# Token mixer, attention block and expert network on one core: constants loaded late, selection and experts in one program block, TensorE fed during the search

## The chip, the cores and the metric

The kernel runs on one core of a Trainium2 chip. The metric is device time in microseconds for one execution. Engines are called by their short names in the rows: PE is TensorE, DVE is VectorE, ACT is ScalarE, POOL is GpSimd, SP is SyncE, which here only issues DMAs.

## What is computed

Three layers run one after the other on 16 sequences of 512 tokens with 128 channels. The first mixes two 64-channel halves with four small attentions, the second is an attention block with two-layer projections, and the third is an expert network in which each of 8 experts picks its own 1024 tokens out of all 8192:

```python
h = _L0_tok_ref(x, w1, ..., w12, alpha, gamma)
h = h + _L0_attn_ref(_layernorm(h), We1, be1, We2, be2, Wk1, bk1, Wk2, bk2)
h = h + _L0_ffn_ref(_layernorm(h), Wr, W1, b1, W2, b2)

def _L0_ffn_ref(x, Wr, W1, b1, W2, b2):          # x flattened to 8192 x 128
    probs = jax.nn.softmax(x_flat @ Wr, axis=0)  # over the tokens, 8 experts
    vals, idx = jax.lax.top_k(probs.T, C)        # C = 1024 tokens for each expert
    selected = x_flat[idx]
    h = gelu(einsum('ecd,edf->ecf', selected, W1) + b1)
    out_e = einsum('ecf,efd->ecd', h, W2) + b2
    output = zeros.at[idx].add(vals[..., None] * out_e)
```

## The kernel before

The program has three blocks; at the end of a block all engines meet.

**First block: the mixer and the attention block.** It is software-pipelined over the 16 sequences. For each engine a table, `ORDER_TEXT`, gives the steps of one turn with an offset: `AUG@2` in turn i is the step AUG of sequence i+2, `STORE_ROW@-2` the step STORE_ROW of sequence i-2. SP's turn is STORE_ROW@-2, LOAD_X@3, STORE_H@-1, AUG@2, where AUG copies row maxima into `q_st` (L491), STORE_H writes the sum so far to `out` (L499) and STORE_ROW writes `row`, the normalised tokens with their router logits, to `table_scratch` (L527). There is one buffer `row`, so DVE's step M_XN2 (L827, `row<-h,mv,rstd`) of sequence m waits until the store of sequence m-1 has landed. In DVE's order M_KT and M_QT follow it, in PE's order M_ROW (L929, transposes of `row`) stands ahead of M_E, M_S1, PV and all the rest of the turn. In this kernel the function `load_later_parts` (L501) is called ahead of STORE_ROW of sequence 0. It issues 15 DMAs that the later blocks need: six constants, `iota` (1 MB), and weights and biases of experts 0 and 1.

**Second block: the selection.** The threshold of each expert is found by a search of 15 steps (L1385 to L1425, L1491 to L1495). In each, DVE counts with two operations and ACT with one how many of a row's 512 values pass three candidates, PE sums the counts over the rows of an expert in one matmul (L1494, 128x128 by 128x3), and DVE makes the next candidates. PE waits for the counts; DVE waits for the sums. Then each chosen token gets its place in the list by two scans, and PE turns the places by four transposes (L1506).

**The lists.** The token numbers of an expert are put in order of place by matmuls on one-hot matrices. `digits` (L1448) splits a place into a high and a low part; `low_hots` and `high_hots` compare them with `iota`. The experts are in groups, 0, then 1 and 2, then 3 and 4, and so on. `list_sums` (L1287) does 64 small matmuls for a group, the first 32 of which need the first half of `hot_hi`, and `list_out` (L1301) copies the result to `idx`. The second block makes the list of group 0; the one-hots `hot_hi` of group 1, its sums and its list stand at the start of the third block.

**Third block: the experts.** There are 16 tiles of 512 tokens, two for each expert. For tile n POOL issues 4 indirect DMAs that fetch rows by `idx` (gather, L1567) and later 4 that add the result to `out` (scatter, L1575). PE transposes the gathered rows (`turn`, L1682), multiplies by W1 (`hidden`, L1693) and W2 (`output`, L1703); ACT does the gelu; DVE copies `gT` and makes `y` (L1641, L1648). POOL's order is gathers 0 to 3, then for each n: at even n the wait until the scatters of n-2 and n-1 have landed (two tiles of one expert have no token in common, tiles of different experts can), scatter(n), gather(n+5); gather(4) follows scatter(0).

Of the kernel before, what the change touches and what calls it, by code (L numbers as in the profile page):

```python
# [27 lines left out]
ALU = mybir.AluOpType  # L28
# [3 lines left out]
B, L, C = 16, 512, 64  # L32
D = C // 8
P = 128
NC = L // P
# [20 lines left out]
MAX_ROW = 61  # L56
# [89 lines left out]
def build(nc, A, out):  # L146
# [4 lines left out]
    with ctx:  # L151
# [297 lines left out]
        def _(sp):  # L449
# [37 lines left out]
            def aug(t, k):  # L487

                sp.wait_ge(nmT_ok, after("NM_CP", t))
                sp.sem_inc(sp_waits, 1)  # L490
                sp.dma_start(q_st[MAX_ROW:MAX_ROW + 6, :, :]  # L491
                             .rearrange("r p (c q) -> r (p c) q", q=P),
                             nm_T[:, :]).then_inc(aug_in, 16)

            def store_h(m, k):
                sp.wait_ge(h2_ok, after("M_H2", m) * NC)
                sp.sem_inc(sp_waits, 1)
                dst = out[bass.ds(m, 1), :, :].rearrange("a (c p) n -> p (a c) n", p=P)
                sp.dma_start(dst, h2[:, :, :]).then_inc(h2_out, 16)  # L499

# [11 lines left out]

            def store_row(m, k):
                if isinstance(m, int) and m == 0:
                    load_later_parts()
                if isinstance(m, int) and m == B - 1:

                    sp.wait_ge(lgT_out, 16 * (B - 1))
                    for j in range(NC):
                        sp.dma_start(lgs[0:(B - 1) * E, j * P:(j + 1) * P],  # L520
                                     lg_d[0:B - 1, j, 0:E, :]).then_inc(sel_in, 16)
                sp.wait_ge(xn2_ok, after("M_XN2", m) * NC)
                sp.sem_inc(sp_waits, 1)
                sp.wait_ge(rowlg_ok, after("M_LGT_CP", m))
                sp.sem_inc(sp_waits, 1)
# [739 lines left out]

        def high_hots(dve, g):

            if g >= 2:
                dve.wait_ge(idx_ps, g - 1)
            for half in range(2):  # L1270
                at = slice(half * CB // 2, (half + 1) * CB // 2)
                for i, e in enumerate(GROUPS[g]):
                    nc.vector.tensor_tensor(  # L1273
                        hot_hi[g % 2][:, i, :, at], iota[:, :, at],
                        one_column(hi_b, e, HI, at), ALU.is_equal).then_inc(hot_ok, 1)
# [43 lines left out]
        second_block = ExitStack()  # L1319
        block = second_block.enter_context(nc.Block())  # L1320

        @block.sync
        def _(sp):

            sp.wait_ge(h2_out, 16 * B)
            sp.wait_ge(row_out, 16 * B)

        @block.gpsimd
        def _(pool):
# [4 lines left out]
        @block.scalar  # L1334
        def _(act):
# [13 lines left out]
        @block.vector  # L1349
        def _(dve):  # L1350
# [97 lines left out]
            def digits(src, part, experts):  # L1448

                n0 = [0]  # L1450
# [4 lines left out]
                es = slice(experts.start, experts.stop)  # L1455
                dst = placeT[:, part]
                done(nc.vector.tensor_scalar(dst, src, -1.0, None, ALU.add))
                first = 5 * (experts.start > 0)
# [11 lines left out]
            digits(placed[:, 0, :], slice(0, CB), range(0, 1))  # L1470
            low_hots(dve, 0)
            high_hots(dve, 0)
            digits(placed[:, 1:E, :], slice(CB, L), range(1, E))
            low_hots(dve, 1)
            list_out(dve, 0)

        @block.tensor
        def _(pe):
# [12 lines left out]
            for i in range(N_STEPS):  # L1491
                pe.wait_ge(count_ok, 2 * i + 2)
                pe.wait_ge(sign_ok, i + 1)
                nc.tensor.matmul(m_ps[0][:, 0:3], group[:, :], count[:, :], start=True, stop=True)\  # L1494
                    .then_inc(sums_ok, 1)  # L1495
            pe.wait_ge(rank_st, 3)
# [6 lines left out]
                             start=False, stop=True).then_inc(offs_ps, 1)  # L1503
            pe.wait_ge(place_ok, 5)
# [36 lines left out]
        third_block = ExitStack()  # L1541
        block = third_block.enter_context(nc.Block())
# [13 lines left out]
        def _(pool):  # L1556
# [26 lines left out]

            for n in range(4):
                gather(n)
            for n in range(TILES):
# [10 lines left out]
                if n + 5 < TILES:  # L1597
                    gather(n + 5)

        @block.scalar  # L1600
        def _(act):
# [10 lines left out]

            for n in range(TILES):
# [14 lines left out]
        def _(dve):  # L1628
# [24 lines left out]
            high_hots(dve, 1)  # L1653
# [19 lines left out]
        def _(pe):  # L1673
# [35 lines left out]
            list_sums(pe, 1)  # L1709
# [12 lines left out]
        third_block.close()  # L1722
# [41 lines left out]
```

## Time and profile before

| | us |
|---|---|
| median of 3 timed runs | 939.32 (939.07 to 940.18) |
| profiled execution | 935.88, of which the span of the trace is 933.8 |
| PE busy | 771.4 (83% of the span) |
| POOL busy | 513.2 (55%) |
| DVE busy | 573.3 (61%) |
| first block | up to about 646 |
| search, places and list of group 0 | 646 to 712 |
| experts | 712 to 933.8 |

The share of busy time is an average over stages with different limits, so each stage is read by itself: who waits for whom there, and which chain ends last. The granted clock is the share of full speed that TensorE got: 1.0 is 2.4 GHz and 0.5 is 1.2 GHz.

### The profile page before, as it was taken

The page shows a single profiled execution, that of the slowest core. Times are in us where ns is not written, and L with a number is a line of the kernel's source. Part 1 is how long each engine was busy: PE and PEld are TensorE (multiplying, and loading weights), DVE is VectorE, ACT ScalarE, POOL GpSimd, SP SyncE. Part 2 cuts the span into 40 slices and gives each one's busy share as a digit, 9 for nine tenths or more (in the row PEclk, how much of TensorE's full clock was granted, in tenths as well). Part 3 has the DMA queues.
Part 4 walks back from the last instruction along what each step waited for, and adds up shares of the span by engine and source line. Part 5 has one row for each costly group of instructions (what it writes and reads, how often), then busy time and mean ns, then how long its engine had stood idle before and what let it go on. Part 6 is the DMA issues. An engine that isn't in the chain of part 4 may idle for free. (4 is left out here: it accounts for less than half of the span.)

```text
span 933.8 us, 14662 instructions
## 1 busy us (share of the span) xinstructions
PE 771.4 (83%) x4432; PEld 441.0 (47%) x4432; DVE 573.3 (61%) x1285; ACT 472.1 (51%) x787; POOL 513.2 (55%) x377
## 2 busy tenths in 40 slices
PE   4489998999999999999999999973226999998750
PEld 1134553554544545545535534552126677765540
DVE  4366885887888787878878878543776533322110
ACT  3546755657667567567477475431221532352330
POOL 2547547357466475484583575300003678888875
PEclk9699999999999999999999999976555877899785
DMA  1000022100100100101101100001000244344332
GB/s 49 12 12 12 1 83 71 39 24 16 39 22 15 38 17 21 38 0 38 38 0 38 40 12 28 16 27 34 0 0 21 37 73 66 68 69 94 43 33 27
DMA packets 48410, 30.62 MB, mean 33 GB/s; under 512 B 10348, under 2 KB 43884, under 8 KB 48236
## 3 DMA queue, kind: packets, MB, share of 16 engines
q1 hardware_dynamic: 37100, 21.37, 8.3%
q0 software_dynamic: 11264, 8.66, 6.9%
q8 instruction: 25, 0.41, 0.2%
q14 instruction: 21, 0.17, 0.1%
HBM read 15.98 MB, written 13.83 MB: 32 GB/s over the span
## 5 line engine op out<-in xcount | busy, mean ns | idle before, releaser
L765 DVE TENSOR_REDUCE nmax<-scores 128x2 f32<-128x1024 f32 x128 | 151.4, 1218 | 19.3 <-PE scores L1035 17.8
L677 ACT ACTIVATE pT<-scores 128x1024 f32<-128x1024 f32 x128 | 129.7, 1037 | 62.3 <-PE scores L1052 61.1
L584 POOL TENSOR_TENSOR p_sum<-p_sum,pT 128x1024 f32<-128x1024 f32 x64 | 150.9, 2358 | 6.4 <-POOL p_sum L584 5.7
L1575 POOL DMA_INDIRECT out<-y,idx x64 | 103.9, 1623 | 26.9 <-issue 18.3
L592 POOL TENSOR_SCALAR rstd<-var 128x4 f32<-128x4 f32 x32 | 6.2, 193 | 192.4 <-DVE var L822 192.4
L1567 POOL DMA_INDIRECT g_sb<-table_scratch,idx x64 | 63.9, 999 | 87.1 <-issue 85.0
L575 POOL TENSOR_TENSOR p_sum<-pT 128x1024 f32<-128x1024 f32 x32 | 75.3, 2352 | 57.2 <-ACT pT L677 56.0
L1617 ACT ACTIVATE hT<-scores,b 128x512 f32<-128x512 f32 x64 | 43.3, 687 | 99.3 <-PE scores L1693 99.3
L1703 PE MATMUL tmisc<-w,hT 128*128 128x128 f32 x512 | 65.5, 290 | 14.3 <-ACT hT L1617 14.3
L1703 PEld LDWEIGHTS tmisc<-w,hT 128*128 128x128 f32 x512 | 62.4, 203 | 18.8 <-ACT hT L1617 18.8
L827 DVE TENSOR_SCALAR row<-h,mv,rstd 128x128 f32<-128x128 f32 x64 | 50.7, 851 | 30.1 <-POOL rstd L595 18.6
L1693 PE MATMUL scores<-gT,w 128*128 128x512 f32 x128 | 65.9, 663 | 1.2 <-DVE gT L1633 1.2
L1142 PE MATMUL tmisc<-e_sb,p2T 128*128 128x128 f32 x512 | 62.9, 283 | 0.8 <-ACT p2T L723 0.8
L1142 PEld LDWEIGHTS tmisc<-e_sb,p2T 128*128 128x128 f32 x512 | 60.0, 197 | 2.1 <-issue 1.1
L1077 PE MATMUL tmisc<-pT,v_sb 128*64 128x512 f32 x256 | 60.4, 615 | 0.0
L1052 PE MATMUL scores<-q_st,k_st 64*128 64x512 bf16 x256 | 51.1, 400 | 10.6 <-DMA q_st<-nm_T 5.1
L1077 PE MATMUL mmisc<-pT,v_sb 128*64 128x512 f32 x256 | 58.5, 599 | 0.0
L1096 PE MATMUL mmisc<-xnT,w_in 128*128 128x512 f32 x96 | 51.0, 642 | 8.2 <-ACT xnT L693 8.2
L1035 PE MATMUL scores<-k_st,q_st 64*128 64x512 bf16 x256 | 46.3, 401 | 12.2 <-POOL q_st L562 9.3
L562 POOL TENSOR_TENSOR k_st<-rest,part 128x512 bf16<-128x512 f32 x32 | 36.4, 1157 | 29.0 <-PE scores L1052 18.8
L716 ACT ACTIVATE probs<-mmisc,nmax 128x512 f32<-128x512 f32 x48 | 32.9, 687 | 35.0 <-DVE nmax L875 35.0
L1052 PEld LDWEIGHTS scores<-q_st,k_st 64*128 64x128 bf16 x256 | 12.8, 95 | 79.0 <-issue 59.3
(188 smaller groups left out, 1543.3 us busy)
## 6 DMA issues: line engine op xcount, KB each, us to landing
table_scratch<-row SPq DMA_DIRECT2D x16, 272.0 KB, 2.4
xT<-in_x SPq DMA_DIRECT2D x16, 256.0 KB, 2.7
out<-h SPq DMA_DIRECT2D x16, 256.0 KB, 2.7
w<-in_w SPq DMA_DIRECT2D x16, 256.0 KB, 3.5
iota_sb<-in_iota SPq DMA_DIRECT2D x1, 1024.0 KB
g_sb<-table_scratch,idx POOLq DMA_INDIRECT x64, 2.5
out<-y,idx POOLq DMA_INDIRECT x64, 3.3
logits_scratch<-lgT SPq DMA_DIRECT2D x15, 64.0 KB, 2.0
```

The source lines that it names most:

```text
L575: nc.gpsimd.tensor_tensor(p_sum[:, 2 * p:2 * p + 2, :], pT[:, 0, 2 * p:2 * p + 2, :], pT[:, 1, 2 * p:2 * p + 2, :], ALU.add).then_inc(sum_ ...
L584: nc.gpsimd.tensor_tensor(p_sum[:, 2 * p:2 * p + 2, :], p_sum[:, 2 * p:2 * p + 2, :], pT[:, kc, 2 * p:2 * p + 2, :], ALU.add).then_inc(sum ...
L677: nc.scalar.activation(pT[:, kc, 2 * p:2 * p + 2, :], s_ps[BANKS["P2", k][0] - 4][:, :, :], ACT.Exp, scale=SC_T).then_inc(p_ok, 1)
L765: nc.vector.tensor_reduce(nmax[:, at:at + 2], s_ps[BANKS["P1", k][0] - 4][:, :, :], AX.X, ALU.max, negate=True).then_inc(max_ok, 1)
L1052: last = nc.tensor.matmul(ps[:, h, :], k_st[r, int(p == h), kc * P:(kc + 1) * P], q_st[r, p, :], start=True, stop=True)
L1077: last = nc.tensor.matmul(ps[h * C:(h + 1) * C, :], v_sb[:, kc, a, :], pT[:, kc, a, :], start=kc == 0, stop=kc == NC - 1)
L1096: nc.tensor.matmul(ps[:, :], w_in[:, j * P:(j + 1) * P], xnT[:, :], start=True, stop=True).then_inc(one_full, 1)
L1142: last = nc.tensor.matmul(ps[:, q * DM:(q + 1) * DM], p2T[:, kc, q * P:(q + 1) * P], e_sb[:, kc, :], start=kc == 0, stop=kc == NC - 1)
L1567: nc.gpsimd.indirect_dma_start(out=g_sb[:, n % NB, j, :], out_offset=None, in_=tab_d[:, :], in_offset=bass.IndirectOffsetOnAxis(ap=idx[:, ...
L1575: nc.gpsimd.indirect_dma_start(out=out_rows, out_offset=bass.IndirectOffsetOnAxis(ap=idx[:, n // NT, n % NT, j:j + 1], axis=0), in_=y[n % ...
L1693: nc.tensor.matmul(s_ps[f // 2][:, f % 2, :], w1[s][:, f * P:(f + 1) * P], gT[u][:, :], start=True, stop=True).then_inc(f_full, 1)
L1703: last = nc.tensor.matmul(t_ps[u][:, j * P:(j + 1) * P], hT[u][:, f, j * P:(j + 1) * P], w2[s][:, f, :], start=f == 0, stop=f == NF - 1)
```

## The change

- `load_later_parts` is called after AUG of sequence 15 (turn 13), and no longer ahead of STORE_ROW of sequence 0 (turn 2). The 15 DMAs themselves are the same.
- The second and the third block are one. The memory of the selection is no longer given back before the expert buffers are placed. POOL waits by itself for the stores of `row` (before the gathers) and of `h` (before the scatters).
- `keep_warm(n)` issues n matmuls of the identity with 256 columns of ones into `tmisc`, whose result nobody reads: 2 ahead of each of the first two counts' matmuls, 3 ahead of each of the other 13, 3 ahead of the rank matmuls, 2 ahead of the transposes and 5 behind them.
- `digits` is done for expert 0, for experts 1 and 2, and for experts 3 to 7, where it was for 0 and for 1 to 7. The first half of `hot_hi` of group 1 stands ahead of `list_out(0)` and the second half behind it, and PE's sums of group 1 follow those of group 0 at once.
- The gather of the last tile stands behind scatter(11), where it was behind scatter(10).

```diff
             def aug(t, k):
...
+                if isinstance(t, int) and t == B - 1:
+                    load_later_parts()
...
             def store_row(m, k):
-                if isinstance(m, int) and m == 0:
-                    load_later_parts()
...
+        def high_half(dve, g, half):
+
+            if g >= 2 and half == 0:
+                dve.wait_ge(idx_ps, g - 1)
+            at = slice(half * CB // 2, (half + 1) * CB // 2)
+            for i, e in enumerate(GROUPS[g]):
+                nc.vector.tensor_tensor(
+                    hot_hi[g % 2][:, i, :, at], iota[:, :, at],
+                    one_column(hi_b, e, HI, at), ALU.is_equal).then_inc(hot_ok, 1)
...
-            digits(placed[:, 0, :], slice(0, CB), range(0, 1))
+            digits(range(0, 1))
             low_hots(dve, 0)
             high_hots(dve, 0)
-            digits(placed[:, 1:E, :], slice(CB, L), range(1, E))
+            digits(range(1, 3))
             low_hots(dve, 1)
+            high_half(dve, 1, 0)
             list_out(dve, 0)
-
-        @block.tensor
-        def _(pe):
+            high_half(dve, 1, 1)
+            digits(range(3, E))
+
+        def select_pe(pe):
+            def keep_warm(n, width=L // 2):
+
+                for _ in range(n):
+                    nc.tensor.matmul(t_ps[0][:, 0:width], ident[:, :], ones[:, 0:width],
+                                     start=True, stop=True)
+
...
             for i in range(N_STEPS):
+                keep_warm(2 if i < 2 else 3)
                 pe.wait_ge(count_ok, 2 * i + 2)
                 pe.wait_ge(sign_ok, i + 1)
...
+            keep_warm(3)
             pe.wait_ge(rank_st, 3)
...
+            keep_warm(2)
             pe.wait_ge(place_ok, 5)
...
+            keep_warm(5)
 
             list_sums(pe, 0)
-
-        second_block.close()
...
-        own.pop().close()
-        own.append(own[0])
+            list_sums(pe, 1)
...
+            select_pool(pool)
+            pool.wait_ge(row_out, 16 * B)
             for n in range(4):
                 gather(n)
+            pool.wait_ge(h2_out, 16 * B)
...
-                if n + 5 < TILES:
+                if n + 5 < TILES - 1:
                     gather(n + 5)
+                if n == TILES - 5:
+                    gather(TILES - 1)
```

On SP, around turn 2, the loads stood between AUG of sequence 3 and STORE_ROW of sequence 0. Before:

```order
L499 DMA out<-h 128x4x128
L491 DMA q_st<-nm_T 6x8x128
L507 DMA group_sb<-in_group 128x128
L507 DMA before_sb<-in_before 128x128
...
L440 DMA b_1<-in_b 128x128
L527 DMA table_scratch<-row 128x4x136
L535 DMA logits_scratch<-lgT 128x128
L482 DMA xT<-in_x 128x512
```

After the change they stand on SP between AUG of sequence 15 and STORE_ROW of sequence 12:

```order
L513 DMA out<-h 128x4x128
L503 DMA q_st<-nm_T 6x8x128
L493 DMA group_sb<-in_group 128x128
L493 DMA before_sb<-in_before 128x128
...
L440 DMA b_1<-in_b 128x128
L527 DMA table_scratch<-row 128x4x136
L535 DMA logits_scratch<-lgT 128x128
L513 DMA out<-h 128x4x128
```

In both places a store of `row` is directly behind them.

On DVE, from the one-hots of group 0 to the first copy of gathered rows, before:

```order
L1273 TENSOR_TENSOR hot_hi<-iota_sb,hi_b 128x64x32 x2
L1457 TENSOR_SCALAR placeT<-mmisc 128x448
L1460 TENSOR_SCALAR lo_i<-placeT 128x448
L1461 TENSOR_SCALAR hi_i<-placeT 128x448
L1465 CAST lo_b<-lo_i 128x448
L1465 CAST hi_b<-hi_i 128x448
L1258 TENSOR_TENSOR hot_lo<-iota_sb,lo_b 128x1024 x2
L1263 TENSOR_TENSOR hot_tok<-hot_lo,col_b 128x1024 x2
L1308 COPY idx_low<-scores 64x16
L1314 SCALAR_TENSOR_TENSOR idx<-scores,idx_low 64x8 x2
...
L1273 TENSOR_TENSOR hot_hi<-iota_sb,hi_b 128x64x32 x4
L1308 COPY idx_low<-scores 64x16 x2
```

and after:

```order
L1272 TENSOR_TENSOR hot_hi<-iota_sb,hi_b 128x64x32 x2
L1450 TENSOR_SCALAR placeT<-mmisc 128x128
...
L1258 TENSOR_TENSOR hot_lo<-iota_sb,lo_b 128x1024 x2
L1263 TENSOR_TENSOR hot_tok<-hot_lo,col_b 128x1024 x2
L1272 TENSOR_TENSOR hot_hi<-iota_sb,hi_b 128x64x32 x2
L1312 COPY idx_low<-scores 64x16
L1318 SCALAR_TENSOR_TENSOR idx<-scores,idx_low 64x8 x2
L1272 TENSOR_TENSOR hot_hi<-iota_sb,hi_b 128x64x32 x2
L1450 TENSOR_SCALAR placeT<-mmisc 128x320
...
L1312 COPY idx_low<-scores 64x16 x2
```

Half of the four `hot_hi` operations of group 1 moved ahead of the list of group 0, and most of `digits` behind it.

On POOL, the last gather (four DMAs) moved behind one more scatter. Before:

```order
L1567 DMA g_sb<-table_scratch,idx 128x136 x4
L1575 DMA out<-y,idx 8192x128 x4
L1567 DMA g_sb<-table_scratch,idx 128x136 x4
L1575 DMA out<-y,idx 8192x128 x20
```

and after:

```order
L1567 DMA g_sb<-table_scratch,idx 128x136 x4
L1575 DMA out<-y,idx 8192x128 x8
L1567 DMA g_sb<-table_scratch,idx 128x136 x4
L1575 DMA out<-y,idx 8192x128 x16
```

The 20 scatters behind the last gather were those of tiles 11 to 15; now they are those of tiles 12 to 15.

## Rows read from the trace of the kernel before

**Rows 1.** The page, its part on the chain that ended last, by line.

```profile
POOL out L1575 6%; PE scores L1693 3%; PE tmisc L1703 2%; POOL g_sb L1567 2%; PE mmisc L1294 2%; PE scores L1294 1%; DMA out<-y,idx 1%; ACT hT L1617 0%; DVE hot_hi L1273 0%; POOLq L1722 0%; DVE y L1648 0%; DVE y L1641 0%; DVE gT L1633 0%; DVE idx L1314 0%; DVE idx_low L1308 0%
```

**Rows 2.** Timeline, SP's DMA issues: start us, us, what was issued, first block.

```profile
131.00 0.76 SPq L491 DMA_DIRECT2D q_st<-nm_T  x1
...
143.61 0.38 SPq L527 DMA_DIRECT2D table_scratch<-row  x1
...
172.00 0.76 SPq L491 DMA_DIRECT2D q_st<-nm_T  x1
...
207.92 0.77 SPq L491 DMA_DIRECT2D q_st<-nm_T  x1
...
569.16 0.75 SPq L491 DMA_DIRECT2D q_st<-nm_T  x1
570.11 0.38 SPq L527 DMA_DIRECT2D table_scratch<-row  x1
```

**Rows 3.** Timeline, DVE and PE in turns 2 and 14; in brackets idle before, releaser.

```profile
147.16 2.04 DVE L827 TENSOR_SCALAR row<-h,mv,rstd 128x128 f32<-128x128 f32 x4 [6.57 <-DMA table_scratch<-row]
...
579.12 5.38 DVE L827 TENSOR_SCALAR row<-h,mv,rstd 128x128 f32<-128x128 f32 x4 [1.63 <-POOL rstd L595]
...
584.94 0.66 PE L929 MATMUL tmisc<-ident_sb,row 128*128 128x128 f32 x4
```

**Rows 4.** Stretches: length, busy us of PE, PEld, DVE, ACT, POOL, PEclk, DMA share, GB/s.

```profile
600.00:610.00 10.00, 7.07 (x56) 6.14 (x54) 7.10 (x32) 1.87 (x4) 1.84 (x4) 1.00 0.11 28
...
652.00:696.00 44.00, 9.15 (x32) 7.85 (x32) 34.24 (x143) 12.22 (x30) 0.00 (x0) 0.50 0.00 0
...
748.00:750.00 2.00, 2.00 (x16) 2.00 (x15) 0.00 (x0) 0.00 (x0) 1.39 (x3) 0.50 1.16 271
```

**Rows 5.** Timeline, one search step: PE's count matmul and DVE's reading of it.

```profile
665.14 0.59 PE L1494 MATMUL mmisc<-count,group_sb 128*128 128x3 f32 x2 [2.07 <-DVE flags L1389]
665.84 0.16 DVE L1404 SCALAR_TENSOR_TENSOR passed<-mmisc,search_sb 128x3 f32<-128x3 f32 x1 [0.61 <-PE mmisc L1494]
```

**Rows 6.** Timeline, PE: place transposes, hidden matmuls of tiles 0 and 1.

```profile
699.20 1.11 PE L1506 MATMUL mmisc<-ident_sb,place 128*128 128x128 f32 x4 [1.83 <-DVE place L1445]
...
726.19 5.65 PE L1693 MATMUL scores<-gT,w 128*128 128x512 f32 x8 [1.21 <-DVE gT L1633]
...
736.30 3.60 PE L1693 MATMUL scores<-gT,w 128*128 128x512 f32 x8
```

**Rows 7.** Timeline, the lists of groups 0, 1 and 2 on PE and DVE.

```profile
708.32 1.29 DVE L1263 TENSOR_TENSOR hot_tok<-hot_lo,col_b 128x1024 bf16<-128x1024 bf16 x2
711.22 0.17 DVE L1308 COPY idx_low<-scores 64x16 f32<-64x16 f32 x1 [1.60 <-PE scores L1294]
...
712.18 4.63 DVE L1273 TENSOR_TENSOR hot_hi<-iota_sb,hi_b 128x2048 bf16<-128x2048 bf16 x4 [0.41 <-PEq L1512]
...
714.68 9.45 PE L1294 MATMUL scores<-hot_tok,hot_hi 128*128 128x64 bf16 x64 [3.50 <-DVE hot_hi L1273]
...
744.35 9.44 PE L1294 MATMUL mmisc<-hot_tok,hot_hi 128*128 128x64 bf16 x64
```

**Rows 8.** Timeline, the POOL chain of the experts and its last tiles.

```profile
738.80 1.83 POOL L1575 DMA_INDIRECT out<-y,idx  x1 [2.99 <-DVE y L1648]
...
888.18 0.66 PE L1682 MATMUL mmisc<-ident_sb,g_sb 128*128 128x128 f32 x4 [1.80 <-DMA g_sb<-table_scratch,idx]
...
896.86 1.55 POOL L1575 DMA_INDIRECT out<-y,idx  x1 [2.70 <-DMA out<-y,idx]
...
908.08 0.69 DVE L1648 TENSOR_TENSOR y<-y,wt 128x512 f32<-128x512 f32 x1
...
914.06 1.55 POOL L1575 DMA_INDIRECT out<-y,idx  x1 [2.60 <-DMA out<-y,idx]
```

**Rows 9.** The page, mean of POOL's indirect DMA issues by line.

```profile
L1575 POOL DMA_INDIRECT out<-y,idx x64 | 103.9, 1623 | 26.9 <-issue 18.3
L1567 POOL DMA_INDIRECT g_sb<-table_scratch,idx x64 | 63.9, 999 | 87.1 <-issue 85.0
```

More of the change, by code:

```diff
@@ L485, in load_x @@
                     load_rest()
[L487 to L499, printed above, removed]
             def load_later_parts():
@@ L511, in load_later_parts, with aug, store_h @@
                     load_expert(sp, e, e)
+            def aug(t, k):
+                sp.wait_ge(nmT_ok, after("NM_CP", t))
+                sp.sem_inc(sp_waits, 1)
+                sp.dma_start(q_st[MAX_ROW:MAX_ROW + 6, :, :]
+                             .rearrange("r p (c q) -> r (p c) q", q=P),
+                             nm_T[:, :]).then_inc(aug_in, 16)
+                if isinstance(t, int) and t == B - 1:
+                    load_later_parts()
+            def store_h(m, k):
+                sp.wait_ge(h2_ok, after("M_H2", m) * NC)
+                sp.sem_inc(sp_waits, 1)
+                dst = out[bass.ds(m, 1), :, :].rearrange("a (c p) n -> p (a c) n", p=P)
+                sp.dma_start(dst, h2[:, :, :]).then_inc(h2_out, 16)
             def store_row(m, k):
-                if isinstance(m, int) and m == 0:
-                    load_later_parts()
                 if isinstance(m, int) and m == B - 1:
@@ L1264, in low_hots @@
                                         one_column(col_b, e, LO), ALU.mult).then_inc(hot_ok, 1)
+        def high_half(dve, g, half):
[6 more added lines that the diff above has]
+                    one_column(hi_b, e, HI, at), ALU.is_equal).then_inc(hot_ok, 1)
         def high_hots(dve, g):
-            if g >= 2:
-                dve.wait_ge(idx_ps, g - 1)
             for half in range(2):
[L1271 to L1275, printed above, removed]
+                high_half(dve, g, half)
         def row_hots(act, g):
@@ L1317, in list_out, with select_pool @@
                         op1=ALU.add).then_inc(idx_ok, 1)
[L1319 to L1329, printed above, removed]
+        def select_pool(pool):
             nc.gpsimd.memset(ones[:, :], 1.0).then_inc(ones_ok, 1)
@@ L1332, in _, with select_act @@
                 nc.gpsimd.memset(cur[h][:, :], 0.0).then_inc(ones_ok, 1)
-        @block.scalar
-        def _(act):
+        def select_act(act):
             act.wait_ge(sel_in, N_SEL)
@@ L1347, in _, with select_dve @@
             row_hots(act, 1)
-        @block.vector
-        def _(dve):
+        def select_dve(dve):
             steps = [0]
@@ L1446, in _, with digits @@
                 .then_inc(place_ok, 1)
-            def digits(src, part, experts):
-                n0 = [0]
+            digit_parts = [0]
+            def digits(experts):
                 def done(instruction):
                     instruction.then_inc(digits_st, 1)
-                es = slice(experts.start, experts.stop)
+                src = placed[:, experts.start:experts.stop, :]
+                part = slice(experts.start * CB, experts.stop * CB)
                 dst = placeT[:, part]
                 done(nc.vector.tensor_scalar(dst, src, -1.0, None, ALU.add))
-                first = 5 * (experts.start > 0)
+                first = 5 * digit_parts[0]
+                digit_parts[0] += 1
                 dve.wait_ge(digits_st, first + 1)
@@ L1539, in build @@
         Y_ST = 1
-        third_block = ExitStack()
-        block = third_block.enter_context(nc.Block())
+        second_block = ExitStack()
+        block = second_block.enter_context(nc.Block())
         out_rows = out.rearrange("b l n -> (b l) n")
@@ L1611, in weights @@
                     bias=nmx8[:, e:e + 1]).then_inc(we_ok, 1)
+            select_act(act)
             for n in range(TILES):
@@ L1651, in result @@
                     .to_broadcast([P, NC, DM]), ALU.mult).then_inc(y_ok, 1)
-            high_hots(dve, 1)
+            select_dve(dve)
             list_out(dve, 1)
@@ L1707, in output @@
                 last.then_inc(o_full, 1)
-            list_sums(pe, 1)
+            select_pe(pe)
             turn(0)
@@ L1720, in _ @@
                     list_sums(pe, LIST_AFTER[n])
-        third_block.close()
+        second_block.close()
 def layout(i):
```

## The prediction

> **What bounds the kernel now.** I read the page's chain by line first: it ends in POOL's scatters, L1575, and goes back through the expert matmuls and the list sums [rows 1]. So the end is set by POOL, and POOL's start by what comes before it. I then read SP's timeline in the first block, the stretches for the clock, and the timeline of the search, of the lists and of the last tiles. The reader is to see four things. In turn 2 something costs a whole turn about 5 us. In the search PE and DVE wait for each other, at a granted clock of 0.5. Ahead of the experts PE waits for one-hots. From the first scatter at 738.80 [rows 8] POOL never pauses by more than its 0.3 us between issues, but for two waits of 2.70 and 2.60 us [rows 8]. From there PE is ahead of POOL, so what starts POOL's first scatter sooner moves the end by as much.
>
> **Loads, the place they leave.** AUG is issued at 131.00, 172.00 and 207.92 [rows 2]: one turn takes 41.0 us, the next 35.9. The 15 loads hold SP from AUG to the store of `row` at 143.61, the store lands late, and DVE waits 6.57 us for the buffer, until 147.16 [rows 3]. Without them the turn should take 35.9 us: 5.1 us gained.
>
> **Loads, the place they come to.** Behind them there is again a store of `row`. AUG of sequence 15 is at 569.16 and the store at 570.11 [rows 2], 0.95 us later. With the loads between, the store comes 12.6 us behind AUG (143.61 less 131.00), and DVE may write `row` another 3.55 us later (147.16 less 143.61 [rows 2, 3]), so at AUG plus 16.2. In this trace DVE starts at 579.12 [rows 3], AUG plus 10.0. DVE starts 6.2 us later. Its four operations took 5.38 us here, while POOL was adding, and 2.04 us in turn 2 [rows 3]; they end at 584.50 now. If they take 2.0 to 2.6 us, they end at AUG plus 18.2 to 18.8, 2.9 to 3.5 us later than now; if 5.4, 6.2 us later. PE's transposes of `row` start at 584.94 [rows 3], hardly behind DVE, and all of PE's turn stands behind them, so the delay goes through to the end of the block. I take 3.2, because POOL's next sum waits for an ACT step that stands behind the transposes, so POOL is quieter there. PE's longer pause may also bring its clock down for a while; on the nearest price, 5.65 against 3.60 us for the same eight records [rows 6], that is 0 to 2 us, and I take 0.8. Cost: 4.0, bounds 2.9 to 8.2. **Net of the move: 5.1 less 4.0, a gain of 1.1**, bounds -3.1 and +2.2.
>
> Why DVE took 5.38 us is weighed once more with a page. The row shows four operations of 128x128 that took 5.38 us beside POOL and 2.04 us where POOL was idle part of the time [rows 3]. The Trainium skill, "Advanced Engine Details and Errata", VectorE Performance Modes, says that GpSimd and two-port VectorE instructions block each other at a shared port. By that rule the write of `row` in turn 14 is as long as POOL happens to be busy at its new time. That is the second rival below.
>
> **Search.** A step has DVE's two counts, PE's matmul (0.59 us), a DVE step that waited 0.61 us for it, and the new candidates [rows 5]; PE had been idle 2.07 us. The stretch ran at a clock of 0.50, with PE busy 9.15 of 44 us [rows 4]. PE's work is on the path, so a faster clock shortens it. What the count matmul takes at full clock no row shows. The nearest are four transposes: 1.11 us at the low clock [rows 6], 0.66 us at the high one [rows 3], 0.45 us saved over four. Bounds for the count matmul: 0.11 (one transpose) and 0.30 (half of 0.59); I take 0.2, since it has two weight loads. In the first three steps DVE has filler work to do and only the third gains, about 0.1. So 12 x 0.2 + 0.1 = 2.5, and 0.45 for the four place transposes: 2.95.
>
> What the added matmuls cost. Four hidden matmuls with 512 columns take 3.60 us at full clock [rows 6], 0.9 each, so one of 256 columns takes 0.45, and three take 1.3 us, well inside the pause of 2.07 us. At the low clock they take twice that, 1.7 us for two, which fits, and 2.6 for three, which doesn't: each such step is 0.5 us longer. The clock rose during the first hidden tile after about 4 us, which is why tile 0 took 5.65 us [rows 6], so it should be up by the third or fourth step. I charge half a step's excess, 0.25. **Gain of the search: 2.7.** Does the clock stay? With three matmuls PE works 1.3 + 0.4 us of some 2.45. In 600 to 610 it was busy 7.07 of 10 us with short pauses and stayed at 1.00 [rows 4], which speaks for it.
>
> The Trainium skill, "TensorE: Matmul & The Clock Gate", Why this matters for your kernels, asks for continuous work to get the full clock and for no long pauses to keep it. By it alone the pauses of the search are no reason for a low clock; the row with 2.07 us pauses at 0.50 differs [rows 4, 5], and by the row short work between short pauses isn't enough. If the page's condition on pauses were all that counts, the 2.7 would be had with far fewer matmuls; the sum stays as it is.
>
> **Lists.** The list of group 0 is ready at 711.22 [rows 7]. Then come the meeting of the engines (0.41 us), four `hot_hi` operations (4.63 us, PE starts after the first two), and PE's sums from 714.68, 9.45 us [rows 7]. After the change DVE has no more to do ahead of the first half than before: `hot_tok` ends at 709.61 with all of `digits` ahead of it [rows 7], and about 1 us sooner with 128 columns in place of 448. The first half, 2.3 us, is then done at 711.0, against 711.9 if the shorter `digits` saves nothing. PE ends group 0 at 711.2. So group 1 starts at 711.2 to 711.9 and not at 714.68: 2.8 to 3.5 us sooner. The second half is done at about 714.2, and PE needs it half way, at 715.9. **Gain 3.4**: the sums, the list, the copy of `gT` and the first hidden matmuls (726.19 [rows 6]) follow each other and move with it. POOL's eight first gathers start at about 712.6; all sixteen take some 21 us and are done about 1 us ahead of the first result, so the first scatter moves by 3.4 as well. The clock does nothing for these sums: group 2 took 9.44 us though it began at full clock, group 1 took 9.45 at the low one [rows 7], and the clock went to 0.50 in the course of group 2 [rows 4]. So the warm clock is lost again in the lists, and the first hidden tile is as cold as now.
>
> **Last gather.** The wait ahead of scatter(12), 2.70 us [rows 8], is for scatter(11) to land. A gather, 4 x (0.999 + 0.3) = 5.2 us [rows 9], or 4.8 as the last ones ran, now stands inside it. Of the 2.70, the 0.3 that POOL always pauses remains: **gain 2.4**. The gather itself ends 7.5 us later, so PE's transposes for tile 15 start at about 895.7 on this trace's clock and not at 888.18; the last `y` is made at 908.77 now [rows 8], so at about 916.3. Scatter(15) starts at 914.06 + 7.4 = 921.5 now [rows 8], 919.1 afterwards: it has 2.8 us to spare, less than a microsecond of which a colder clock could take. Nothing takes the place of that wait. The wait of 2.60 stays.
>
> **Sum.** 1.1 + 2.7 + 3.4 + 2.4 = 9.6 us. In the profiled execution, 935.88 us with a span of 933.8, that gives a span of 924.2. The median of the timed runs is 939.32, 3.4 us above the profiled one, and I take the same difference off it: 929.7.
>
> **Rivals.** (A) All goes as said: 929.7, chance 0.60. (B) The loads are paid back in full at their new place: DVE writes `row` beside a busy POOL in 5.4 us again, and the clock falls. For it: rows 3, with 5.38 us. Against: in turn 2 it took 2.04. Cost 8 instead of 4: 933.7, chance 0.14. (C) The clock goes up and down in the search: each low stretch makes a step 0.5 us longer, each high one 0.2 shorter, net nothing. For it: the work per step is little more than half of the step. 939.32 - 6.9 = 932.4, chance 0.15. (D) The delay at the new place is hidden, because the block runs out of work: 5.1 gained and nothing paid, 925.7. Against it: PE's transposes start 0.4 us behind DVE's last write. Chance 0.06. (E) The other side: the clock never rises in the search, since PE also waits there. Then 13 steps take 2.6 + 0.6 us of PE where PE had 2.66, 0.55 longer each, 7.2, and the five matmuls behind the transposes delay the list by 0.6: 7.8 lost and 2.7 not gained. 939.32 - 6.9 + 7.8 = 940.2, slower than before. It decides from about 0.5 us for each of the 13 steps. Against it: three such matmuls at the low clock fill PE wholly, and dense work brought the clock up in the first hidden tile [rows 6]. Chance 0.03. (F) The last gather comes too late and PE sets the end: 2.4 not gained, 932.1, chance 0.02; with 2.8 us to spare it is unlikely.
>
> **How the numbers follow.** The range takes A with its bounds and the most of B and C: 926.5 to 934.2. What is above is E and the worst of B, below it D. A measurement of this kernel can tell about 0.2%, 1.9 us, from no change. Faster by more than that: A, B, C, D and F, less the chance of two bad ends at once: 0.93. Within it: 0.05. Slower: 0.02.
>
> **What would show it.** AUG to AUG in turn 2 is 35.9 us. In turn 14 the store of `row` comes 12.6 us behind AUG, and DVE's write of `row` ends about 3 us later behind AUG than now. In the search the clock is 1.0 from the third or fourth step on, and a step takes 2.45 us and not 2.66; steps of 3.2 us mean that it is low. The sums of group 1 follow those of group 0 within 0.7 us and still take 9.4 us. The wait ahead of scatter(12) is 0.3 us, and the last `y` is ready before scatter(14) ends. The prediction is wrong if the turn-14 delay is much above 4 us, or if the search's steps get longer.

## The result, and the profile after

| | before | after |
|---|---|---|
| median of the timed runs, us | 939.20 (938.65 to 940.18, 4 runs) | 926.28 (925.15 to 926.59, 4 runs) |
| profiled execution, us | 935.88 | 926.04 |
| its span, us | 933.8 | 924.2 |
| granted clock, mean of the span | 0.895 | 0.922 |

The ratio is 0.9859, with a 95% interval of 0.9842 to 0.9876: 12.9 us faster, where 9.6 were forecast. The time lies 3.4 us below the predicted one and 0.2 us below the stated range, so the prediction missed. In a second comparison the same two kernels took 926.74 us (4 runs) and 937.74 (13 runs), a ratio of 0.9886 (0.9869 to 0.9904), 11.0 us apart.

The spans tell another story than the medians: 933.8 became 924.2, which is the predicted span to a tenth. That match is luck in part: of the terms behind it some came out higher in this pair of traces and others lower, as shown below. I go through the places in time order.

SP in turn 13, timeline: start, us, what was issued.

```profile
564.53 0.76 SPq L503 DMA_DIRECT2D q_st<-nm_T  x1
565.34 0.45 SPq L493 DMA_DIRECT2D group_sb<-in_group  x1
...
572.29 3.14 SPq L440 DMA_DIRECT2D b<-in_b  x2
575.63 0.38 SPq L527 DMA_DIRECT2D table_scratch<-row  x1
```

AUG of sequences 3 and 4 is now at 131.47 and 167.36, so turn 2 takes 35.89 us and not 41.0 [rows 2]. In turn 13 the store of `row` stands 11.1 us behind AUG. On DVE and PE:

```profile
142.69 3.33 DVE L827 TENSOR_SCALAR row<-h,mv,rstd 128x128 f32<-128x128 f32 x4 [1.63 <-PE tmisc L1096]
...
579.78 3.12 DVE L827 TENSOR_SCALAR row<-h,mv,rstd 128x128 f32<-128x128 f32 x4 [6.91 <-DMA table_scratch<-row]
...
582.96 1.12 PE L929 MATMUL tmisc<-ident_sb,row 128*128 128x128 f32 x4 [4.18 <-DVE row L827]
...
587.33 1.13 PE L1128 MATMUL mmisc<-kT,qT 64*128 64x512 f32 x4
```

The wait of 6.57 us in turn 2 [rows 3] is gone, and one of 6.91 us stands in turn 14. `row` starts at AUG plus 15.25 (before: plus 9.96), takes 3.12 us, and PE's transposes run at the low clock, 1.12 us for four where they took 0.66 [rows 3]. PE's step M_S1 (L1128) starts at 587.33, 22.80 us behind AUG.

The search, PE, its second and third step, its last, and what follows it:

```profile
651.64 2.05 PE L1478 MATMUL tmisc<-ones,ident_sb 128*128 128x256 f32 x4
654.24 0.59 PE L1497 MATMUL mmisc<-count,group_sb 128*128 128x3 f32 x2 [0.55 <-DVE flags L1381]
654.69 2.91 PE L1478 MATMUL tmisc<-ones,ident_sb 128*128 128x256 f32 x6
657.39 0.43 PE L1497 MATMUL mmisc<-count,group_sb 128*128 128x3 f32 x2
...
687.63 0.38 PE L1497 MATMUL mmisc<-count,group_sb 128*128 128x3 f32 x2 [0.67 <-DVE flags L1381]
687.87 1.54 PE L1478 MATMUL tmisc<-ones,ident_sb 128*128 128x256 f32 x6
...
692.08 2.06 PE L1478 MATMUL tmisc<-ones,ident_sb 128*128 128x256 f32 x4
694.18 1.11 PE L1511 MATMUL mmisc<-ident_sb,place 128*128 128x128 f32 x4
...
698.95 16.61 PE L1298 MATMUL scores<-hot_tok,hot_hi 128*64 128x32 bf16 x128 [1.41 <-DVE hot_hi L1272]
...
717.69 6.14 PE L1699 MATMUL scores<-gT,w 128*128 128x512 f32 x8 [1.27 <-DVE gT L1639]
```

And the clock by stretches: length, busy us of PE, PEld, DVE, ACT, POOL, PEclk, DMA share, GB/s.

```profile
634.00:657.00 23.00, 11.60 (x39) 7.65 (x40) 10.53 (x40) 4.72 (x11) 0.92 (x4) 0.50 0.08 22
658.00:690.00 32.00, 22.70 (x102) 16.15 (x101) 25.79 (x113) 9.78 (x24) 0.00 (x0) 1.00 0.00 1
691.00:696.00 5.00, 4.44 (x17) 3.38 (x17) 3.62 (x10) 0.00 (x0) 0.00 (x0) 0.66 0.00 0
...
702.00:722.00 20.00, 18.73 (x111) 15.81 (x111) 9.92 (x22) 4.49 (x4) 10.90 (x12) 0.50 0.15 35
```

In the search the granted clock is 1.0 (2.4 GHz) from the fourth step on, with PE busy 22.7 of 32 us, where it had been 0.50 (1.2 GHz) with 9.15 of 44 [rows 4]. Two count matmuls stand 2.46 us apart (685.17 and 687.63) and PE's matmul takes 0.38 to 0.39 us, not 0.59 [rows 5]. The clock falls again before the place transposes, which still take 1.11 us [rows 6]. The sums of groups 0 and 1 are one row now, 16.61 us, with no 3.50 us of waiting inside [rows 7].

POOL's tail, every wait over 0.4 us behind the first scatter, and the first issue behind the moved gather:

```profile
730.76 1.84 POOL L1575 DMA_INDIRECT out<-y,idx  x1 [2.92 <-issue]
...
886.62 1.62 POOL L1575 DMA_INDIRECT out<-y,idx  x1 [0.30 <-issue]
...
904.20 1.55 POOL L1575 DMA_INDIRECT out<-y,idx  x1 [2.50 <-DMA out<-y,idx]
...
917.49 1.56 POOL L1575 DMA_INDIRECT out<-y,idx  x1 [0.30 <-issue]
```

and the last `y` on DVE:

```profile
907.62 0.69 DVE L1654 TENSOR_TENSOR y<-y,wt 128x512 f32<-128x512 f32 x1
```

Scatter(12) starts at 886.62 with 0.30 us of waiting, where it had 2.70 [rows 8]. The last `y` is ready at 908.31, 3.3 us before the last of the four issues of scatter(14) ends (911.60) and 3.6 before scatter(15) starts (911.91), so the moved gather is in time. What is left is the one wait of 2.50 us.

### The profile page after: what moved, and what is told of

It reads as the page before. It is cut to its first block, busy times and chain, and to the rows that moved or that the text cites. A ratio compares the mean times of both kernels' runs of the same rounds, so it can differ in the third digit from the quotient of the medians.

```text
span 924.2 us, 14867 instructions
## 1 busy us (share of the span) xinstructions
PE 794.7 (86%) x4538; PEld 455.7 (49%) x4538; DVE 572.9 (62%) x1290; ACT 471.9 (51%) x787; POOL 513.1 (56%) x377
## 4 chain that ended last, share of the span: by engine, by line
PE 62%; DVE 11%; issue 9%; POOL 7%; ACT 6%; DMA 2%; SPq 2%; POOLq 0%; DVEq 0%; ACTq 0%
PE tmisc L1077 6%; PE mmisc L1077 6%; PE tmisc L1142 6%; PE scores L1699 5%; PE tmisc L1709 5%; PE tmisc L929 4%; POOL out L1575 4%; PE scores L1035 4%; PE mmisc L1128 4%; ACT pT L677 3%; PE mmisc L1298 3%; PE mmisc L929 3%; DVE flags L1381 2%; DVE row L827 2%; PE scores L1298 2%
```

## The experiments

The theory is the prediction's sum: four parts, each with its own stretch. Its rivals are B to F, and, once the result was known, that before's own times are not what three or four runs showed. All medians below stand beside runs of the kernel before on the same chip: 938.29 us for the first four kernels (35 runs, 933.86 to 940.61), 937.74 for the next four (13 runs), 937.29 for the last four (11 runs). A gain in us is what the ratio lacks to 1, times that median; the ratio does not follow the medians exactly, so the difference of two medians can lie up to 1.3 us from it. Every kernel computes the whole output.

**The kernel before once more.** No edit.

> The kernel before, unchanged, for its spread and a second trace. Theory one (the profiled execution of before was a lucky one: its low-clock spells lay where they cost little): this trace is 2 to 4 us longer than 933.8, some 936.5 to 937.5, and the difference sits in stretches where the granted clock is 0.5 in one trace and 1.0 in the other. Theory two (what lies around the span differs, 2 us in one execution and 5 in others): the span is again 933.8 while the time is 939.

Measured 937.15 us (933.94 to 940.57, 12 runs), ratio 0.9991 (0.9972 to 1.001). Between nothing and nothing there is 1.1 us, and single runs of one kernel lie 6.7 us apart. The mean clock doesn't order them: a span of 933.8 and one of 938.3 both have 0.895. Theory two falls: in all 47 of these executions the time is 1.7 to 2.1 us above the span, so the spread lies within the span. Theory one isn't shown either: the profiled execution has a span of 934.7, not 936.5 to 937.5. It is again one of the shorter ones and takes the same 77.46 us from AUG of sequence 15 to the row maximum of the selection as the first trace, so neither trace shows where an execution of 938 us spends the rest.

**The loads alone, moved as in the change.**

```diff
 aug(t, k):
+    if isinstance(t, int) and t == B - 1:
+        load_later_parts()
 store_row(m, k):
-    if isinstance(m, int) and m == 0:
-        load_later_parts()
```

> Only the loads are moved. The prediction's sum: 5.1 gained in turn 2, 4.0 paid in turn 14, so 938.2 against 939.2. The traces of before and after put the end of the first block 2.95 us earlier, so theory one gives 936.3, part of it a low-clock spell in the last sequence that became shorter. Were the loads what the missing 3.3 us are about, 932 to 934.

Measured 935.34 us (12 runs), ratio 0.9982 (0.9964 to 0.9999): 1.7 us (0.1 to 3.4; the medians lie 2.9 apart). Turn 2 took 35.89 us, and in turn 14 the same wait as in the changed kernel stood:

```profile
579.95 2.96 DVE L827 TENSOR_SCALAR row<-h,mv,rstd 128x128 f32<-128x128 f32 x4 [7.08 <-DMA table_scratch<-row]
```

So most of the 5.1 us is paid back, as the sum has it. D (nothing is paid) falls, though the changed kernel's median lies nearest to its number, 925.7: that is chance.

**The matmuls nobody reads, alone.**

```diff
+keep_warm(2 if i < 2 else 3)
 pe.wait_ge(count_ok, 2 * i + 2)
...
+keep_warm(3)
 pe.wait_ge(rank_st, 3)
...
+keep_warm(2)
 pe.wait_ge(place_ok, 5)
...
 last.then_inc(placeT_ps, 1)
+keep_warm(5)
```

> Only the added matmuls. The trace of the changed kernel has a search 2.1 us shorter (transposes at the low clock included), so 937.1; the prediction had 2.7, 936.5. If the added matmuls also change where the clock is low behind the search, up to 1.5 us either way.

Measured 935.41 us (928.55 to 938.84, 12 runs), ratio 0.9965 (0.9941 to 0.9989): 3.3 us. The size 2.7 is inside the interval (1.0 to 5.5 us), which is wide since single runs lie 10 us apart. In its trace the stretch from the row maximum to the first digit took 51.53 us, 2.2 less than before.

**The last gather alone.**

```diff
-if n + 5 < TILES:
+if n + 5 < TILES - 1:
     gather(n + 5)
+if n == TILES - 5:
+    gather(TILES - 1)
```

> Only the last gather is moved. The prediction: 2.4 us less, 936.8. If port collisions of the scatters with DVE at new places take some of it, as the trace of the changed kernel suggests (9.6 at the end against 10.2 at scatter 12), 1.8 us less, 937.4. If PE sets the end instead, no gain, 939.2.

Measured 935.18 us (12 runs), ratio 0.9962 (0.9946 to 0.9979): 3.6 us (2.0 to 5.1). From the first to the last scatter it took 186.86 us (739.04 to 925.90), against 188.29 before (738.80 to 927.09 [rows 8]), with one wait of 2.73 us left in the tail.

**The changed kernel once more.** No edit.

> The changed kernel, unchanged, for its spread. The kernel before spreads from 933.9 to 940.6 over 35 executions with a median of 938.3, and the four in which it stood against the change lay at 938.7 to 940.2. If the change was flattered by that (theory one), the changed kernel now stands 9 to 11 us below it, median 926 to 929. If the change itself gives 13 us (theory two), it is at 925.3.

Measured 926.74 us (925.52 to 928.15), ratio 0.9886 (0.9869 to 0.9904), span 924.4: the gain is 10.7 us by the ratio and 11.0 by the medians, not 12.9.

**The lists alone**: the changed kernel with the loads and the last gather where they were, and keep_warm issuing nothing, which is the edit shown.

```diff
-for _ in range(n):
+for _ in range(0):
     nc.tensor.matmul(t_ps[0][:, 0:width], ident[:, :], ones[:, 0:width],
```

> One block and the new order of one-hots and list sums alone; loads, added matmuls and last gather as before. The prediction's term is 3.4 us: 934.9 against 938.3. If the clock's low spells shift with it, 1 us either way.

Measured 934.52 us (8 runs), ratio 0.9963 (0.9951 to 0.9975): 3.5 us. The sums of both groups:

```profile
706.18 16.66 PE L1298 MATMUL scores<-hot_tok,hot_hi 128*64 128x32 bf16 x128 [3.66 <-DVE hot_hi L1272]
```

Here the clock was 0.50 before them and all through, and they take as long (16.66 us) as in the changed kernel (16.61), where it was 1.0 for their first 3 us and 0.50 from 702 on.

**The changed kernel without the added matmuls.** The same edit, the rest as changed.

> The changed kernel without any added matmul. If they give the 2.1 us that the trace shows in the search, 2 us above the changed kernel; if the 3.3 us that they gave alone are due to where the clock is low behind the search, 2 to 4 us above it with more spread.

Measured 929.62 us (6 runs), ratio 0.9913 (0.9898 to 0.9928), against 0.9886 with them: 2.5 us, near the 2.7 of the sum, though the two intervals just overlap. In its trace the stretch from the row maximum to the first digit took 53.78 us; with the matmuls 51.69 and, in the second trace, 52.07.

**The loads behind the two stores and not ahead of them**, the rest as changed. This is where a version better than both should lie, if the cost in turn 14 comes from the store that stands behind the loads.

```diff
 aug(t, k):
-    if isinstance(t, int) and t == B - 1:
-        load_later_parts()
 store_row(m, k):
     ...
     sp.dma_start(lg_d[...], lgT[:, :]).then_inc(lgT_out, 16)
+    if isinstance(m, int) and m == B - 4:
+        load_later_parts()
```

> The changed kernel with the 15 loads behind the store of row of sequence 12 and its logits, one SP step later. If the 4 us paid in turn 14 are that store waiting for the loads, they are gone: DVE writes row of sequence 13 at AUG plus 10 us as before, and the time is 2 to 4 us below the changed kernel. If they are paid for the transfers themselves or for a busy port, the time stays.

Measured 923.18 us (921.18 to 926.37, 4 runs), ratio 0.9857 (0.9837 to 0.9877), span 919.4: its median is 3.6 us below that of the changed kernel on the same chip, the lowest of any version. With 4 runs of each the two intervals still overlap slightly, so the size is uncertain; the traces show the cause. SP, DVE and PE in turn 14:

```profile
564.83 0.76 SPq L503 DMA_DIRECT2D q_st<-nm_T  x1
565.78 0.38 SPq L525 DMA_DIRECT2D table_scratch<-row  x1
...
574.80 5.38 DVE L827 TENSOR_SCALAR row<-h,mv,rstd 128x128 f32<-128x128 f32 x4 [1.64 <-POOL rstd L595]
...
583.26 1.13 PE L1128 MATMUL mmisc<-kT,qT 64*128 64x512 f32 x4
```

DVE starts `row` at AUG plus 9.97 again. PE's first M_S1 group stands 18.43 us behind AUG; in the changed kernel it is 22.80 (587.33 less 564.53). That is 4.4 us for the store behind the loads. Where the search starts 3.5 are left (75.57 us behind AUG and not 79.11). Other traces bear this out and show how far it varies: with the loads behind the stores the way from AUG to the row maximum is 75.56 to 75.58 us in all three, with the loads ahead of them it is 79.11, 79.12, 81.28, 81.32, 81.35 and 85.37.

**One added matmul where there were 2, 3 or 5**, the rest as changed.

> The changed kernel, each keep_warm issuing one matmul in place of 2, 3 or 5. PE then works about 0.45 + 0.4 us of a search step of some 2.5 us at full clock, or 0.9 + 0.6 of 2.66 at the low one. It tells whether it is the amount of added work or only the broken pause that brings the clock up. Amount counts: the granted clock stays at 0.50 through the search, a step takes 2.66 us as in the kernel before, the stretch from rmax to the first digits operation is 53.7 us as there, and the time is 2 to 2.5 us above the changed kernel: about 928.9. A broken pause is enough: the clock goes to 1.0 as with three matmuls, 51.7 us, same time as the changed kernel, 926.7. The sign for the rival by which the added work itself costs something at the low clock would be more than 53.7.

Measured 930.15 us (6 runs), ratio 0.9934 (0.9909 to 0.9958). PE and the clock in its search:

```profile
666.62 0.59 PE L1497 MATMUL mmisc<-count,group_sb 128*128 128x3 f32 x2 [1.01 <-DVE flags L1381]
667.07 1.20 PE L1478 MATMUL tmisc<-ones,ident_sb 128*128 128x256 f32 x2
```

```profile
648.00:692.00 44.00, 25.98 (x66) 15.07 (x67) 32.58 (x142) 13.03 (x32) 0.00 (x0) 0.50 0.00 1
```

The clock stayed at 0.50 all through, with pauses of 1.01 us where before had 2.07, and the stretch from the row maximum to the first digit took 53.77 us, as without any (53.78). So here breaking the pause wasn't enough; with three matmuls in it the clock rose. It also bears on rival E: at the low clock one matmul in each pause costs nothing in this stretch. (The timed ratio is 0.002 above that of the kernel with none; the intervals overlap.)

**More matmuls, sooner**: the kernel with the loads behind the stores, ten of 128 columns ahead of PE's first wait in the selection, three ahead of the wait for `sel_st`, three and not two ahead of the place transposes.

```diff
+for _ in range(10):
+    nc.tensor.matmul(t_ps[0][:, 0:P], ident[:, :], ident[:, :], start=True, stop=True)
 pe.wait_ge(ones_ok, 3)
...
+keep_warm(3)
 pe.wait_ge(sel_st, 6)
...
-keep_warm(2)
+keep_warm(3)
 pe.wait_ge(place_ok, 5)
```

> The kernel with the loads behind the store of row 12, and with more matmuls nobody reads: ten of 128 columns ahead of the selection's first wait on PE, three ahead of the wait for the sixth value of sel_st, and three in place of two ahead of the place transposes. Theory: in the changed kernel two to three search steps run before the clock is up, and it falls again in the rank part so that the place transposes take 1.11 us and not 0.66. With the added work the clock is up one or two steps sooner (0.4 to 0.5 us) and the transposes take 0.66 (0.45 us): about 0.9 us less than the same loads without it, 922.3. Rival: PE's small matmuls ahead of the search wait behind the added ones, or the clock does not come up sooner: the same 923.2 or up to 1 us more.

Measured 926.31 us (6 runs), ratio 0.9886 (0.9868 to 0.9905), span 922.3, 2.9 us above the span of the kernel that it starts from. PE's timeline:

```profile
639.69 4.60 PE L1482 MATMUL tmisc<-ident_sb 128*128 128x128 f32 x20 [4.38 <-PEq L1169]
644.22 0.59 PE L1486 MATMUL mmisc<-ident_sb,rmax 128*1 128x128 f32 x2
...
653.82 2.91 PE L1478 MATMUL tmisc<-ones,ident_sb 128*128 128x256 f32 x6
...
693.49 0.66 PE L1514 MATMUL mmisc<-ident_sb,place 128*128 128x128 f32 x4 [0.63 <-DVE place L1437]
```

The transposes take 0.66 us, but the search gained nothing more: the clock was up ahead of the first step and low again in the second and third (the six records at 653.82 took 2.91 us, where they take 1.54 at 1.0), so the first five count matmuls span 11.13 us, against 11.16 in the changed kernel. And PE issued the ten as soon as it arrived, at 639.69 and at the low clock; the row maximum came at 640.69 (DVE's row of 0.69 us from 640.00), and the small matmul that the rest waits for started only at 644.22, 4.2 us behind the start of the maximum and not 0.8 as in the changed kernel (644.47 less 643.64): 3.4 us lost. The rival's first reason was right, the small matmuls wait behind the added ones, and the price was higher than the 1 us it named.

**The last gather as before**, the rest as changed.

> The changed kernel with the last gather behind scatter(10) as in the kernel before; all else as changed. Theory: the wait of 2.6 to 2.7 us ahead of scatter(12) is back, the stretch from the first to the last scatter is 188.3 us and not 186.7, and the time is 1.5 to 2.4 us above the changed kernel, 928.2 to 929.1. Rival, by which the gain of the gather was due to another cause (where the clock is low in these runs): the same time as the changed kernel, 926.7.

Measured 928.64 us (6 runs), ratio 0.9914 (0.989 to 0.9939), against 0.9886 (0.9869 to 0.9904) for the changed kernel: 2.6 us, but the intervals overlap, so the timed runs alone don't decide. Its trace has the wait back, and 188.06 us from the first to the last scatter:

```profile
890.11 1.55 POOL L1575 DMA_INDIRECT out<-y,idx  x1 [2.58 <-DMA out<-y,idx]
...
907.41 1.55 POOL L1575 DMA_INDIRECT out<-y,idx  x1 [2.54 <-DMA out<-y,idx]
```

**The loads behind the stores, alone**, in the kernel before.

> The kernel before with the 15 loads moved, and nothing else, to behind the stores of row and of the logits of sequence 12. Theory: turn 2 takes 35.9 us and not 41.0, DVE starts row in turn 14 at AUG plus 10.0 as before and not at AUG plus 15.3, so nothing is paid back there: 5.1 us less, 932.6 to 933.2 against 937.7. Rival: the 15 issues on SP delay the store of the next turn or PE's low-clock stretches shift, so that 1 to 3 us of it are paid back: 934 to 936. The same loads one place sooner gave 1.7 us.

Measured 930.23 us (929.21 to 934.77, 6 runs), ratio 0.9932 (0.991 to 0.9954): 6.4 us (4.3 to 8.4), where the loads one place sooner gave 1.7 (0.1 to 3.4). Moving this one call gave more than any part of the change did alone, though the intervals overlap. The 5.1 of turn 2 lie inside its interval, and its trace has a little more: AUG of sequence 15 stands at 564.42, 4.7 us sooner than before, and from there to the row maximum it took 75.55 us and not 77.46. Most of that last 1.9 is the clock. PE's step M_PV of the last sequence, of this kernel:

```profile
622.77 3.81 PE L1142 MATMUL tmisc<-e_sb,p2T 128*128 128x128 f32 x32 [0.93 <-ACT p2T L723]
```

and of the kernel before, with the stretch around it:

```profile
627.76 5.45 PE L1142 MATMUL tmisc<-e_sb,p2T 128*128 128x128 f32 x32 [0.77 <-ACT p2T L723]
```

```profile
621.00:631.00 10.00, 8.68 (x35) 6.41 (x33) 1.47 (x3) 3.80 (x10) 0.00 (x0) 0.50 0.12 36
```

The same 32 records take 1.6 us longer where the clock is down. That these 1.6 us are due to the moved loads isn't shown: the kernel with the added matmuls alone, whose loads stand in turn 2 as before, has this row at 3.81 us too (and 75.20 us for the way), and the changed kernel without the added matmuls has it at 6.35.

## Why the prediction was right and wrong

**The step that failed** is the last of the sum: "The median of the timed runs is 939.32, 3.4 us above the profiled one, and I take the same difference off it". The difference wasn't carried over to the changed kernel. After the change the profiled execution, 926.04, lies 0.2 us below its median of 926.28; the plain 935.88 less 9.6 would have given 926.3, which would have been luck too, since 935.88 is among the short executions of its kernel. The difference was no constant of profiling, nor a property of the kernel, but one draw against three. 35 runs of the kernel before reach from 933.86 to 940.61 around 938.29, and 3 of them lie below 935.88; the three runs at hand, 939.07 to 940.18, were all above that median. This step is not the whole miss: from 938.29 the forecast gain of 9.6 gives 928.7, still 2.4 us above the measured median, and in the second comparison 11.0 us were gained and not 9.6. No one term can be shown to hold this rest, since every term lies inside the interval of its own timed run. The range carried the same mistake: it was built from the bounds of the terms and had nothing for where the two kernels' executions fall in a spread of 7 us.

What sets that spread was not traced run by run, since only one execution of each has a profile. Two traces of one kernel show stretches of low clock at other times: in the changed kernel the clock fell at 620 us and again at 634 in one trace, at 608 and at 635 in the other, and the way from AUG to the row maximum took 79.11 and 81.35 us; their whole spans differ by only 0.2. In the kernel without the added matmuls the profiled execution was the slowest of six, 934.83 us where the median was 929.62, and there that way took 85.37 us. So differences of 2 to 6 us in this stretch are shown between executions with the same code in it; that they make up the whole spread is argued.

**The loads.** Predicted: 5.1 gained and 4.0 paid. Turn 2 came out at 35.89, so 5.1 is right. The price is right at its place: M_S1 stands 22.80 us behind AUG, where before had it at 18.73 (587.89 less 569.16), 4.1 later. Before:

```profile
587.89 1.13 PE L1128 MATMUL mmisc<-kT,qT 64*128 64x512 f32 x4
```

The steps within were off both ways, so that the sum fits so well is partly luck. The store came after 11.1 us and not 12.6, since its 15 issues took less time there, and DVE waited another 4.15 us for it and not 3.55. Then the write took 3.12 us and not 2.0 to 2.6: POOL's sum, from 579.72, still ran beside it; in the five other traces with the loads at this place it took 2.42 to 2.96. The transposes cost 0.46 more at the low clock. Behind that the last sequence gave some back, its M_PV at 3.81 us and not 5.45, and the search started 3.0 us sooner than before (643.64 against 646.62), where 1.1 was predicted. These 3.0 are one pair of executions. Over six traces with the loads at the new place the row maximum starts at 643.64 to 650.15, with a median of 645.4, and over five with the loads in turn 2 at 643.10 to 648.77, with a median of 646.6: 1.2 us between them, near the 1.1 of the sum, but inside a spread of 6.

The Trainium skill, "Advanced Engine Details and Errata", VectorE Performance Modes, lets GpSimd and two-port VectorE instructions block each other. The traces agree in so far as POOL's presence goes with the longer times: the four operations of `row` took 2.04, 3.12, 3.33 and 5.38 us at different places beside POOL. By B's version of that rule the write would have taken 5.4 us in turn 14, and it didn't: the delay had moved it behind most of POOL's work.

**The search.** Predicted 2.7. Measured 2.0 in the first trace (53.73 to 51.69 us from the row maximum to the first digit), 1.7 in the second (52.07), 2.5 in the timed runs, 2.2 in the trace of the added matmuls alone. The count matmul gained the 0.2 us, the step is 2.46 and not 2.66, and the clock came up in the third step. The term that was mis-sized is "0.45 for the four place transposes": the rank part leaves PE longer pauses than the search, the clock fell at 691.9, and they took 1.11 us as before. C and E fall: in both traces of the changed kernel the clock is at 1.0 through the rest of the search, it neither flickers nor stays down. But with one matmul in place of three it does stay down, so this gain has an edge close by.

The Trainium skill, "TensorE: Matmul & The Clock Gate", Why this matters for your kernels, warns of long idle gaps. Here pauses of 1.01 us at 0.50, in the kernel with one added matmul, show that short pauses alone don't bring the full clock back; 0.67 us between denser work did. By the pause rule alone that kernel would have had the gain of the changed one, and it had none.

**The lists.** Predicted 3.4. From the list of group 0 to the first copy of gathered rows, 14.13 us before became 10.64: 3.5. Timed alone: 3.5. The sums took the same time whether the clock was at 1.0 or 0.50 when they began, as said.

**The first tile.** Predicted: as cold as now. Its hidden matmuls took 6.14 us and not 5.65 [rows 6], which gave back 0.5: the clock was still at 0.50 well into it, over 4.3 us from its start at 717.69 to 722.00. It is no fixed price: the second trace has 5.50 us and the kernel with the loads behind the stores 5.29.

**The last gather.** Predicted 2.4. The waits and the usual 0.3 us between POOL's issues, summed from the first to the last scatter, went from 38.5 to 36.0 us, 2.5 less: right. But the stretch shrank by 1.6 only (188.29 to 186.73), since the 112 issues themselves took 0.9 us longer in this execution (152.3 against 151.3). In the second trace of the changed kernel they took 150.6, and the stretch 185.25. So the term was right and its trace blurred by how long a scatter takes, 1.55 or up to 2.65 us. F falls: `y` was in time, with 3.6 us to spare where 2.8 were forecast.

**The sum.** 3.0 for the loads, 2.0, 3.5, less 0.5, and 1.6 for the tail: 9.6, the span's own difference. It equals the forecast because the loads' 1.9 above their term cancel what the search, the first tile and the tail lack. Timed one by one the parts gave 1.7, 3.3, 3.5 and 3.6 us, 12.1 together, each within about 2 us; the whole gave 10.7 to 12.9. No sign shows that the parts hinder each other. What remains open is whether the true gain is 9.6, 11 or more: one pair of profiled executions can't tell, and the intervals of the two ratios reach from 9 to 15 us.

## What to carry to other kernels

A forecast is for the median, so before a difference of two executions is carried over, ask how far single runs of the same kernel lie apart; three runs close together don't tell. When bulk loads are moved on a queue, look at what stands directly behind them: behind the store that someone waits for they cost nothing that a trace shows, ahead of it they gave back 4.4 of 5.1 us. Work added to hold the clock must be enough and must not stand ahead of a matmul that someone waits for: one per pause did nothing, three gained 2 us, ten at the front cost 3.4.

## What the runs showed that I had not expected

- One kernel on one core spreads over 7 us of 938 (0.7%), and within one kernel's runs some values recur to 0.01 us (929.21 twice among 6, 930.86 twice among 12), which hints that the executions fall into a few courses and not into a smooth spread. So few runs don't show it, and why there is a spread is open.
- The clock fell to 0.50 in the list sums although PE was busy 18.73 of 20 us there, and the sums took the same time (16.61 and 16.66 us) whether they began at 1.0 or at 0.50.
- The same 15 DMA issues kept the store of `row` 12.6 us behind AUG in turn 2 and 11.1 us in turn 13, and the last two of them, both of a bias, took 3.14 us together where one constant took 0.45.
